# Fewer row-sum products, issued a step later, and a part of the additions moved to the vector engine, in a causal attention kernel

## The chip, the cores and the metric

The kernel runs on one core of a Trainium2 chip. The metric is the device time of one execution in microseconds (us); the median of three runs stands for a kernel. One further execution was taken with the hardware profiler; its rows are what the text reads. The engines are PE (matrix products; PEld is its weight load), DVE (the vector engine), ACT (the scalar engine), POOL (GpSimd) and SP (which issues DMAs).

## The reference

The input x has 1024 rows of 256 numbers. After a layer norm with a learned modulation there is an attention of 20 heads, then an output projection, a second layer norm, and a matrix product in simulated 8-bit floating point. What matters here is the attention:

```
scores = einsum('bhqd,bhkd->bhqk', q, k) * scale
scores = where(causal, scores, lowest)
attn   = softmax(scores, axis=-1)
out    = einsum('bhqk,bhkd->bhqd', attn, v)
```

The softmax divides by the sum of a row's exponentials. How that row sum is formed is what the change touches.

## The kernel before

The heads are handled in five groups (g = 0 to 4) of four. Queries and keys are cut into eight tiles of 128. A unit is one pair (query tile qt, key tile kt) with kt up to qt, for all four heads of a group at once: 36 units per group, 180 in all, in the order tile 0, tile 1, and so on. `LAST[qt]` is the unit of a tile's diagonal block: 0, 2, 5, 9, 14, 20, 27, 35. Every engine walks through the same list of steps, one step s for a unit, and its own code decides what it does in each. All order is written out by hand; engines wait for each other with semaphores only.

In step s the following happens, in this order on each engine:

- PE computes the scores of unit s + 2 (three products of 128 x 512, L1087, L1089 and L1092; for tiles 0 to 3 and for group 0 a fourth with the row maxima, L1095; a mask on the diagonal, L1097). In tiles 4 to 7 of groups 1 to 4 ACT writes the maxima into the scores' bank ahead of time (`seed`, L802). Then, at steps 0, 2, 5, 9, 12, 14, 17, 20, 24, 27, 31 and 35 (`BATCH_AT`), PE forms the value products of up to four units (L1120), 32 columns of the array per head. Then come the step's side pieces: maxima of score rows (kind "m", L986), projections of the next group's queries ("n0", "n1", "rl", "rh", L943 to L945), the spread of row maxima ("n", L1045), and in the last group the output projection ("y", L997) and transposes ("t", L1005). Side pieces use four banks, which DVE or ACT must have read before PE can fill them again.
- ACT forms the exponentials of unit s + 2 (`probs`, L810, seven buffers), scales row maxima (L770), rounds query parts (`round_turned`, L760, four steps after "rh"), and seeds.
- DVE normalises a tile whose row sums are there (`normalise`, L1435 and L1439) and reads the step's side pieces.
- POOL adds the exponentials of a tile's units up in `added`, one unit after the other (`add_up`, L607); it also combines the turned query halves one step after "rh" (`combine`, L582), takes their remainder five steps after it (`remainder`, L591), and in group 1 works on the gates (L616 to L628). POOL takes its work strictly in this order.
- SP moves the projected queries of the next group to their places by DMA (L466 to L479), strictly in the order "n0", high turned halves, "n1", low turned halves.

The row sums are products with a matrix of ones (L1130, `row_sums`), one set of four small products per unit or per `added` tile. In this kernel, tiles 2 to 6 add up all units but the diagonal one: a set for the diagonal block comes with its value product, and a set for `added` behind it (`added_sums`), in the step of the tile's last unit. Tile 7 adds up six units and has sets for its last two. Tile 1 adds nothing and has two sets, tile 0 has one. That makes 16 sets per group, 20 additions per group on POOL.

All tiles share one output bank, so the first value product of a tile waits until the tile before is normalised. At the start of group 4 DVE waits until every query DMA has landed (L1449 to L1452), since its buffers are used again. The lines:

```
qt, kt = UNITS[u]
number = (g + 1) * len(ADDS) + ADDS.index(u)
pool.wait_ge(exp_done, NS + g * NU + u + 1)
```

Of the kernel before, what the change touches and what calls it, by code (L numbers as in the profile page):

```python
# [10 lines left out]
ALU = mybir.AluOpType  # L11
# [4 lines left out]
NT = S // P  # L16
# [29 lines left out]

ADDED_KEYS = [qt + 1 - (2 if qt == NT - 1 else 1) for qt in range(NT)]
ADDED_TILES = [qt for qt in range(NT) if ADDED_KEYS[qt] >= 2]
# [14 lines left out]
def add_number(u):  # L63

    qt, kt = UNITS[u]
    if qt not in ADDED_TILES or kt >= ADDED_KEYS[qt]:
        return 0
    return ADDS.index(u + (kt == 0)) + 1


# [37 lines left out]
def plan():  # L108
# [9 lines left out]
    for qt in range(3):  # L118
        for i in maxima_of(qt):
# [6 lines left out]
                     ("rl", 1, 23), ("rh", 1, 25), ("n0", 1, 27), ("n1", 1, 30))  # L126
    stacked_then = (("rl", 0, 3), ("rh", 0, 5), ("n0", 0, 8), ("n1", 0, 12),
                    ("rl", 1, 20), ("rh", 1, 22), ("n0", 1, 24), ("n1", 1, 29))
    m_first = (22, 23, 24, 25, 26, 27, 27, 28, 29, 30, 31, 32, 33, 34, 34, 35)
# [4 lines left out]
    for g in range(NG):  # L134
        for i, at in zip(range(N_EARLY, len(ROWMAX)), wide_then if g else wide_first):
            put(g * NU + at, "m", g, i)
        if g > 0:
            for qt, at in zip(SEEDED, (5, 10, 15, 23)):
                put(g * NU + at, "n", g, qt)
        if g < NG - 1:  # L140
            for kind, c, at in stacked_then if g else stacked_first:
                put(g * NU + at, kind, g + 1, c)
            for i in range(N_EARLY):
                put(g * NU + (16 + i if g else m_first[i]), "m", g + 1, i)
    for at, what in ((-4, ("a", 1)), (-2, ("a", 2)), (-1, ("a", 3)), (0, ("a", 4)), (1, ("gate", 0)),
# [73 lines left out]
def build(nc, x_d, wa_d, wqT_d, wkT_d, wrope_d, wrot_d, wv_d, wo_d, fwT_d, fb_d, cols_d, wmod1_d, wmod2_d, wgate_d,  # L219
          ident_d, trig_d, tabc_d, tabs_d, tabf_d, mask_d, mask_kq_d, out_d):  # L220
    ctx = ExitStack()
    with ctx:
# [279 lines left out]
        def _(pool):  # L502
# [92 lines left out]
            def add_up(g, u):  # L595

                qt, kt = UNITS[u]
                number = (g + 1) * len(ADDS) + ADDS.index(u)
                pool.wait_ge(*front[0])
                pool.wait_ge(exp_done, NS + g * NU + u + 1)  # L600
                if kt == 1:
                    pool.wait_ge(sum_done, g * NA + ADDED_TILES.index(qt) + NA - 1)
                    sofar = probs[:, (g * NU + u - 1) % NP_, :]
                else:
                    pool.wait_ge(add_done, number)
                    sofar = added[:, qt % 2, :]
                nc.gpsimd.tensor_tensor(added[:, qt % 2, :], sofar, probs[:, (g * NU + u) % NP_, :], ALU.add).then_inc(add_done, 1)  # L607
                in_turn(add_done, number + 1)
# [23 lines left out]
            for s, pieces in STEPS.items():  # L632
                if 0 <= s < NALL and s % NU in ADDS:
                    add_up(*divmod(s, NU))
# [225 lines left out]
        def _(pe):  # L860
# [277 lines left out]
            for s, pieces in STEPS.items():  # L1138
# [4 lines left out]
                g, u = divmod(s, NU)  # L1143
                if 0 <= s < NALL:
                    for v in BATCH_AT.get(u, ()):
                        value_product(g, v)
                    if u in LAST and LAST.index(u) in ADDED_TILES:
                        added_sums(g, LAST.index(u))
                for kind, pg, i in pieces:
# [27 lines left out]
        def _(dve):  # L1177
# [229 lines left out]
            def piece(kind, g, i):  # L1407
# [18 lines left out]
                else:  # L1426
                    V.tensor_tensor(gbias[:, :], b[:, 0:HID], gate_b[:, :], ALU.mult).then_inc(side_free, 1)

            def normalise(g, qt):
                ob = out_bank(qt)  # L1430
# [12 lines left out]
            for s, pieces in STEPS.items():  # L1443
# [12 lines left out]
                if 0 <= s < NALL:  # L1456
                    if u in LAST:
                        normalise(g, LAST.index(u))
                if s - (NG - 1) * NU - Y_STEP - 2 in LAST:
# [119 lines left out]
```

## Time and profile before

| | |
|---|---|
| median of three runs | 445.69 us (443.68 to 446.08) |
| the profiled execution: its own time | 448.18 us |
| the profiled execution: span of its instructions | 446.4 us |
| PE, DVE, ACT, POOL busy, share of the span | 87%, 67%, 57%, 50% |
| row sum products (L1130) on `probs` and on `added`, PE busy | 20.7 and 12.2 us |
| additions on POOL (L607), count and busy | 100, 128.4 us |

The span runs from the first to the last instruction of the profiled execution; its own time is 1.8 us longer. Busy times of PE overlap a little, because each product is shown until its end while the next one has begun; the distance between the starts of two products is the better measure of what one costs. Idle time of an engine that nobody waits for costs nothing.

### The profile page before, as it was taken

The page shows a single profiled execution, that of the slowest core. Times are in us where ns is not written, and L with a number is a line of the kernel's source. Part 1 is how long each engine was busy: PE and PEld are TensorE (multiplying, and loading weights), DVE is VectorE, ACT ScalarE, POOL GpSimd, SP SyncE. Part 2 cuts the span into 40 slices and gives each one's busy share as a digit, 9 for nine tenths or more (in the row PEclk, how much of TensorE's full clock was granted, in tenths as well). Part 3 has the DMA queues.
Part 4 walks back from the last instruction along what each step waited for, and adds up shares of the span by engine and source line. Part 5 has one row for each costly group of instructions (what it writes and reads, how often), then busy time and mean ns, then how long its engine had stood idle before and what let it go on. Part 6 is the DMA issues. An engine that isn't in the chain of part 4 may idle for free.

```text
span 446.4 us, 9521 instructions
## 1 busy us (share of the span) xinstructions
PE 386.6 (87%) x3458; PEld 284.5 (64%) x3458; DVE 296.9 (67%) x752; ACT 252.5 (57%) x559; POOL 221.7 (50%) x193
## 2 busy tenths in 40 slices
PE   3988998999998989898999898999897999979613
PEld 3865775767776756666776676777665777656401
DVE  4577765766567867665867665867764578644567
ACT  1355343535554578794488794489792246658150
POOL 2255147246680399792285671285671134456502
PEclk9998989999999999999999999999999799999955
DMA  8990000024144044043034044034045000000002
GB/s 250 243 318 5 1 0 3 1 47 104 40 97 96 0 96 95 3 104 87 0 93 100 1 95 95 0 91 101 4 106 152 25 2 1 1 1 1 1 0 94
DMA packets 18016, 28.56 MB, mean 64 GB/s; under 512 B 3761, under 2 KB 7442, under 8 KB 17970
## 3 DMA queue, kind: packets, MB, share of 16 engines
q1 hardware_dynamic: 17538, 27.37, 24.3%
q8 instruction: 27, 0.44, 0.4%
q10 hardware_dynamic: 432, 0.59, 0.4%
q14 instruction: 19, 0.16, 0.1%
HBM read 10.12 MB, written 1.05 MB: 25 GB/s over the span
## 4 chain that ended last, share of the span: by engine, by line
PE 60%; DVE 15%; POOL 9%; ACT 6%; issue 5%; SPq 3%; DMA 1%; POOLq 0%; DVEq 0%; ACTq 0%
PE ps L986 9%; PE ps L1120 7%; PE ps L1087 7%; PE ps L1089 6%; PE ps L1092 6%; POOL added L607 5%; PE ps L997 4%; PE ps L1130 3%; PE ps L1095 3%; POOL q_full L582 2%; DVE rec L1435 2%; SPq L479 2%; ACT shift L770 2%; PE ps L943 2%; DVE row_part L1375 2%
## 5 line engine op out<-in xcount | busy, mean ns | idle before, releaser
L810 ACT ACTIVATE probs<-ps 128x512 f32<-128x512 f32 x180 | 105.7, 591 | 142.4 <-PE ps L1095 75.0
L607 POOL TENSOR_TENSOR added<-added,probs 128x512 f32<-128x512 f32 x70 | 89.9, 1285 | 21.6 <-ACT probs L810 13.3
L986 PE MATMUL ps<-k_hi,q_hi 128*128 128x512 f32 (+2 forms) x240 | 81.7, 394 | 9.3 <-DVE row_part L1375 7.3
L1372 DVE CUSTOM_DVE_ANT_0 ps<-ps,mask 128x128 f32<-128x128 f32 (+3 forms) x160 | 77.0, 500 | 13.9 <-PE ps L986 12.4
L1087 PE MATMUL ps<-q_hi,k_hi 128*128 128x512 f32 x180 | 78.9, 438 | 1.0 <-ACT ps L802 0.7
L1435 DVE RECIPROCAL rec<-ps 128x128 f32<-128x128 f32 x40 | 38.2, 956 | 56.3 <-PE ps L1130 56.3
L1089 PE MATMUL ps<-q_lo,k_hi 128*128 128x512 f32 x180 | 71.8, 399 | 0.0
L1092 PE MATMUL ps<-q_hi,k_lo 128*128 128x512 f32 x180 | 71.8, 399 | 0.0
L1375 DVE TENSOR_REDUCE row_part<-ps 128x1 f32<-128x512 f32 x80 | 54.8, 684 | 20.0 <-PE ps L986 20.0
L802 ACT ACTIVATE ps<-shift 128x512 f32<-128x512 f32 x104 | 60.8, 595 | 2.9 <-ACT shift L788 0.4
L986 PEld LDWEIGHTS ps<-k_hi,q_hi 128*128 128x128 f32 x240 | 43.2, 190 | 29.4 <-DVE row_part L1375 9.8
L607 POOL TENSOR_TENSOR added<-probs 128x512 f32<-128x512 f32 x30 | 38.5, 1285 | 46.6 <-issue 44.9
L1120 PE MATMUL ps<-probs,v_all 128*32 128x128 f32 x1440 | 54.1, 278 | 1.1 <-ACT probs L810 0.7
L770 ACT ACTIVATE shift<-neg_ident,row_max 128x128 fp32r<-128x128 f32 x160 | 50.7, 391 | 1.7 <-DVE row_max L1372 1.7
L1120 PEld LDWEIGHTS ps<-probs,v_all 128*32 128x32 f32 x1440 | 36.2, 110 | 21.9 <-issue 16.1
L1087 PEld LDWEIGHTS ps<-q_hi,k_hi 128*128 128x128 f32 x180 | 34.3, 190 | 10.9 <-ACT ps L802 4.2
L1092 PEld LDWEIGHTS ps<-q_hi,k_lo 128*128 128x128 f32 x180 | 34.4, 191 | 8.1
L582 POOL TENSOR_TENSOR q_full<-q_full 128x512 f32<-128x512 f32 x16 | 20.5, 1281 | 34.3 <-DVE q_full L1350 33.7
L1089 PEld LDWEIGHTS ps<-q_lo,k_hi 128*128 128x128 f32 x180 | 34.2, 190 | 4.1
L1095 PE MATMUL ps<-shift,ones_r 128*128 128x512 f32 x76 | 30.7, 404 | 0.0
L643 POOL TENSOR_TENSOR stat<-stat,mhalf 128x1 f32<-128x1 f32 x8 | 4.4, 554 | 48.4 <-DVE stat L1389 48.4
L591 POOL TENSOR_TENSOR q_full<-q_full 128x512 fp32r<-128x512 f32 x16 | 20.7, 1291 | 7.7 <-ACT q_full L760 6.9
(176 smaller groups left out, 563.7 us busy)
## 6 DMA issues: line engine op xcount, KB each, us to landing
q_hi<-swapped SPq DMA_DIRECT2D x32, 128.0 KB, 2.3
q_lo<-swapped SPq DMA_DIRECT2D x32, 128.0 KB, 2.4
q_hi<-q_full SPq DMA_DIRECT2D x64, 64.0 KB, 2.0
q_lo<-q_full SPq DMA_DIRECT2D x64, 64.0 KB, 2.0
wqT<-in_wqT_dram SPq DMA_DIRECT2D x5, 288.0 KB, 13.8
x<-in_x_dram SPq DMA_DIRECT2D x2, 512.0 KB, 5.4
x<-in_x_dram SPq DMA_DIRECT2D x1, 1024.0 KB, 5.2
out_dram<-oT SPq DMA_DIRECT2D x4, 256.0 KB, 2.3
```

Source lines behind the costliest of these rows:

```text
L607: nc.gpsimd.tensor_tensor(added[:, qt % 2, :], sofar, probs[:, (g * NU + u) % NP_, :], ALU.add).then_inc(add_done, 1)
L770: last = nc.scalar.activation(shift[:, qt, j, :], neg_ident[:, :], ACT.Copy, scale=row_max[:, qt, j:j + 1])
L802: nc.scalar.activation(score_bank(u), shift[:, qt, :, :], ACT.Copy).then_inc(seeded_act, 1)
L810: nc.scalar.activation(probs[:, n % NP_, :], score_bank(u), ACT.Exp, scale=SCALE).then_inc(exp_done, 1)
L986: return nc.tensor.matmul(b[:, 0:wide], q_hi[g % 2][:, j, qt * P:(qt + 1) * P], k_hi[:, k0:k0 + wide], start=True, stop=True)
L1087: nc.tensor.matmul(b, k_hi[:, keys], hi[:, :, part], start=not seeded(g, qt), stop=False, skip_group_check=seeded(g, qt))
L1089: nc.tensor.matmul(b, k_hi[:, keys], lo[:, :, part], start=False, stop=False, skip_group_check=seeded(g, qt))
L1092: last = nc.tensor.matmul(b, k_lo[:, keys], hi[:, :, part], start=False, stop=seeded(g, qt) and not masked, skip_group_check=seeded(g, qt))
L1120: last = nc.tensor.matmul(ps[VD * j:VD * (j + 1), ob, 0:P], v_all[:, kt, VD * h:VD * (h + 1)], probs[:, n % NP_, j * P:(j + 1) * P], start ...
L1372: last = V.tensor_tensor_reduce(b[:, 0:w], b[:, 0:w], mask[:, CH - w:], 1.0, LOWEST, ALU.add, ALU.max, accum_out=dst)
L1375: last = V.tensor_reduce(dst, b[:, 0:w], AX.X, ALU.max)
L1435: V.reciprocal(rec[:, qt % 2, :], ps[:, ob, P:2 * P]).then_inc(rec_done, 1)
```

## The change

Tiles 1 to 6 now add up their diagonal block too, so that each has one set of row sum products, on `added`. Tile 7 stays as it was. That makes 10 sets and 26 additions per group. For tiles 1 to 6 this set and the normalisation move to the step after the tile's last unit (`sums_due`): steps 3, 6, 10, 15, 21 and 28, right after that step's scores. In groups 0 and 4 the additions are done by DVE, ahead of everything else in its step; in groups 1 to 3 by POOL as before. The projections for groups 2 to 4 ("rl", "rh", "n0", "n1", in `stacked_then`) move three and two steps later, and the early row maxima of the next group two steps later.

```diff
-ADDED_KEYS = [qt + 1 - (2 if qt == NT - 1 else 1) for qt in range(NT)]
+ADDED_KEYS = [qt + 1 - (2 if qt == NT - 1 else 0) for qt in range(NT)]
...
+def sums_due(u):
+    if u == LAST[0] or u == LAST[NT - 1]:
+        return [LAST.index(u)]
+    return [LAST.index(u - 1)] if u - 1 in LAST[1:] else []
+
+def adds_on_vector(g):
+    return g in (0, NG - 1)
...
-    stacked_then = (("rl", 0, 3), ("rh", 0, 5), ("n0", 0, 8), ("n1", 0, 12),
-                    ("rl", 1, 20), ("rh", 1, 22), ("n0", 1, 24), ("n1", 1, 29))
+    stacked_then = (("rl", 0, 6), ("rh", 0, 8), ("n0", 0, 11), ("n1", 0, 14),
+                    ("rl", 1, 22), ("rh", 1, 24), ("n0", 1, 26), ("n1", 1, 31))
...
-                put(g * NU + (16 + i if g else m_first[i]), "m", g + 1, i)
+                put(g * NU + (18 + i if g else m_first[i]), "m", g + 1, i)
...
@@ gpsimd @@
-                if 0 <= s < NALL and s % NU in ADDS:
+                if 0 <= s < NALL and s % NU in ADDS and not adds_on_vector(s // NU):
                     add_up(*divmod(s, NU))
...
@@ tensor @@
                 if 0 <= s < NALL:
+                    if u != LAST[NT - 1]:
+                        for qt in sums_due(u):
+                            if qt in ADDED_TILES:
+                                added_sums(g, qt)
                     for v in BATCH_AT.get(u, ()):
                         value_product(g, v)
-                    if u in LAST and LAST.index(u) in ADDED_TILES:
-                        added_sums(g, LAST.index(u))
+                    if u == LAST[NT - 1]:
+                        added_sums(g, NT - 1)
...
@@ vector @@
+            def add_up(g, u):
+                qt, kt = UNITS[u]
+                number = (g + 1) * len(ADDS) + ADDS.index(u)
+                dve.wait_ge(exp_done, NS + g * NU + u + 1)
...
+                if kt == 1:
+                    dve.wait_ge(sum_done, g * NA + ADDED_TILES.index(qt) + NA - 1)
+                    sofar = probs[:, (g * NU + u - 1) % NP_, :]
+                else:
+                    dve.wait_ge(add_done, number)
+                    sofar = added[:, qt % 2, :]
+                V.tensor_tensor(added[:, qt % 2, :], sofar, probs[:, (g * NU + u) % NP_, :], ALU.add).then_inc(add_done, 1)
...
                 if 0 <= s < NALL:
-                    if u in LAST:
-                        normalise(g, LAST.index(u))
+                    if u in ADDS and adds_on_vector(g):
+                        add_up(g, u)
+                    for qt in sums_due(u):
+                        normalise(g, qt)
```

What the change does to the order of the instructions is shown at three places. The first is PE in group 2 at the end of tile 4 (steps 14 and 15). Before, the value products of the last two units, the set on `probs` and the set on `added` stand in one run of small products:

```order
L1120 MATMUL ps<-probs,v_all 32x128 x8
L1130 MATMUL ps<-probs,ones_v 32x128 x4
L1130 MATMUL ps<-added,ones_v 32x128 x4
L986 MATMUL ps<-k_hi,q_hi 128x512 x2
L1087 MATMUL ps<-q_hi,k_hi 128x512
L1089 MATMUL ps<-q_lo,k_hi 128x512
L1092 MATMUL ps<-q_hi,k_lo 128x512
L986 MATMUL ps<-k_hi,q_hi 128x512
L1045 MATMUL ps<-shift,ones_r 128x512
```

Now (line numbers are 14 higher) the set on `probs` is gone, and the set on `added` stands by itself between products that use the whole array:

```order
L1134 MATMUL ps<-probs,v_all 32x128 x8
L1000 MATMUL ps<-k_hi,q_hi 128x512 x2
L957 MATMUL ps<-qc_hi,wst_hi 128x512
L958 MATMUL ps<-qc_lo,wst_hi 128x512
L959 MATMUL ps<-qc_hi,wst_lo 128x512
L1101 MATMUL ps<-q_hi,k_hi 128x512
L1103 MATMUL ps<-q_lo,k_hi 128x512
L1106 MATMUL ps<-q_hi,k_lo 128x512
L1144 MATMUL ps<-added,ones_v 32x128 x4
L1000 MATMUL ps<-k_hi,q_hi 128x512
L1059 MATMUL ps<-shift,ones_r 128x512
```

So a run of small products is opened and closed once more per tile. The second place is POOL in group 1, steps 7 to 14. Before, the combination (L582, not shown, at step 6) stands ahead of tile 3's additions, and tile 4's three additions come after the remainder (L591), with two gate steps (L620, L622) among and behind them:

```order
L607 TENSOR_TENSOR added<-probs 128x512
L607 TENSOR_TENSOR added<-added,probs 128x512
L591 TENSOR_TENSOR q_full<-q_full 128x512 x2
L607 TENSOR_TENSOR added<-probs 128x512
L620 TENSOR_TENSOR gtmp<-gtmp 128x512
L607 TENSOR_TENSOR added<-added,probs 128x512 x2
L622 TENSOR_SCALAR gtmp<-gtmp 128x512
```

Now the combination (L594), the remainder (L603) and both gate steps (L634, L636) stand between tile 3's last addition and tile 4's last one:

```order
L621 TENSOR_TENSOR added<-probs 128x512
L621 TENSOR_TENSOR added<-added,probs 128x512 x2
L594 TENSOR_TENSOR q_full<-q_full 128x512 x2
L621 TENSOR_TENSOR added<-probs 128x512
L634 TENSOR_TENSOR gtmp<-gtmp 128x512
L621 TENSOR_TENSOR added<-added,probs 128x512 x2
L603 TENSOR_TENSOR q_full<-q_full 128x512 x2
L636 TENSOR_SCALAR gtmp<-gtmp 128x512
L621 TENSOR_TENSOR added<-added,probs 128x512
```

Tile 3's additions are free of the combination, and tile 4's have moved behind everything. The third place is POOL in group 2 around tile 6 (steps 22 to 29). Before, the combination is followed by three additions, and the set on `added` is issued at step 27:

```order
L607 TENSOR_TENSOR added<-probs 128x512
L607 TENSOR_TENSOR added<-added,probs 128x512
L582 TENSOR_TENSOR q_full<-q_full 128x512 x2
L607 TENSOR_TENSOR added<-added,probs 128x512 x3
L591 TENSOR_TENSOR q_full<-q_full 128x512 x2
```

Now it is followed by two additions, and the set is issued at step 28:

```order
L621 TENSOR_TENSOR added<-probs 128x512
L621 TENSOR_TENSOR added<-added,probs 128x512 x3
L594 TENSOR_TENSOR q_full<-q_full 128x512 x2
L621 TENSOR_TENSOR added<-added,probs 128x512 x2
L621 TENSOR_TENSOR added<-probs 128x512
L603 TENSOR_TENSOR q_full<-q_full 128x512 x2
```

The combination has moved two steps, the tile's row sums only one.

## Rows read from the trace of the kernel before

**Rows 1.** Windows: us of the stretch, busy us (instructions) per engine, clock, DMA.

```profile
40.00:132.00 92.00, 87.69 (x706) 65.49 (x707) 59.98 (x148) 43.02 (x102) 44.82 (x36) 0.96 0.14 34
132.00:200.50 68.50, 62.66 (x623) 45.06 (x621) 48.98 (x126) 49.23 (x108) 45.53 (x39) 1.00 0.28 66
343.90:388.00 44.10, 42.10 (x343) 31.68 (x344) 33.03 (x90) 21.26 (x44) 15.44 (x16) 0.92 0.07 23
388.00:426.00 38.00, 29.13 (x296) 21.07 (x295) 19.34 (x43) 18.10 (x34) 20.46 (x20) 1.00 0.00 1
```

**Rows 2.** PE's waits, 132 to 334 us: total us, times, longest.

```profile
PE ps L1045 <- ACT shift L770: 4.4, 3, 1.5
PE ps L1130 <- POOL added L607: 3.6, 4, 2.2
```

**Rows 3.** PE's waits, 334 to 426 us, same columns.

```profile
PE ps L1130 <- POOL added L607: 4.2, 4, 1.3
PE ps L986 <- DVE row_part L1375: 3.0, 1, 3.0
PE ps L1045 <- ACT shift L770: 1.5, 1, 1.5
```

**Rows 4.** Timeline of PE, group 3: start us, us, instruction.

```profile
330.20 0.40 PE L1092 MATMUL ps<-q_hi,k_lo 128*128 128x512 f32 x1
330.53 1.08 PE L1120 MATMUL ps<-probs,v_all 128*32 128x128 f32 x32
331.54 0.50 PE L986 MATMUL ps<-k_hi,q_hi 128*128 128x512 f32 x1
331.87 0.40 PE L1087 MATMUL ps<-q_hi,k_hi 128*128 128x512 f32 x1
```

**Rows 5.** Timeline of PE, end of group 1.

```profile
203.93 0.40 PE L1130 MATMUL ps<-probs,ones_v 128*32 128x128 f32 x8
204.15 0.40 PE L1130 MATMUL ps<-added,ones_v 128*32 128x128 f32 x8
```

**Rows 6.** Timeline of POOL, group 2, tile 6: combination and its last addition.

```profile
251.82 2.64 POOL L582 TENSOR_TENSOR q_full<-q_full 128x512 f32<-128x512 f32 x2 [1.49 <-DVE q_full L1350]
...
257.45 1.28 POOL L607 TENSOR_TENSOR added<-added,probs 128x512 f32<-128x512 f32 x1 [0.17 <-ACT probs L810]
```

**Rows 7.** Timeline of PE, group 2: first scores of units 24, 26, 30; tile 6's sums.

```profile
248.23 0.39 PE L1087 MATMUL ps<-q_hi,k_hi 128*128 128x512 f32 x1
...
252.82 0.39 PE L1087 MATMUL ps<-q_hi,k_hi 128*128 128x512 f32 x1
...
259.26 0.40 PE L1130 MATMUL ps<-added,ones_v 128*32 128x128 f32 x8
...
259.87 0.39 PE L1087 MATMUL ps<-q_hi,k_hi 128*128 128x512 f32 x1
```

**Rows 8.** Timeline of PE, group 2: first scores of units 10 and 17.

```profile
222.94 0.50 PE L1087 MATMUL ps<-q_hi,k_hi 128*128 128x512 f32 x1 [0.23 <-ACT ps L802]
...
236.78 0.39 PE L1087 MATMUL ps<-q_hi,k_hi 128*128 128x512 f32 x1
```

**Rows 9.** Groups by line and shape: busy us, mean ns, idle before.

```profile
L607 POOL TENSOR_TENSOR added<-added,probs 128x512 f32<-128x512 f32 x70 | 89.9, 1285 | 21.6 <-ACT probs L810 13.3 <-POOL added L607 6.6 <-POOL wo L628 0.6
L622 POOL TENSOR_SCALAR gtmp<-gtmp 128x512 f32<-128x512 f32 x1 | 1.5, 1493 | 0.1
L620 POOL TENSOR_TENSOR gtmp<-gtmp 128x512 f32<-128x512 f32 x1 | 1.3, 1282 | 0.1
L1364 DVE TENSOR_TENSOR q_lo<-q_full,q_hi 128x512 fp32r<-128x512 f32 x2 | 1.4, 688 | 0.0
```

**Rows 10.** Timeline of all engines near the end of the program.

```profile
439.29 1.27 POOL L666 TENSOR_TENSOR oT<-oT,x 128x512 f32<-128x512 f32 x1 [14.42 <-DVE oT L1512]
...
439.84 1.26 DVE L1516 TENSOR_TENSOR oT<-oT,x 128x512 f32<-128x512 f32 x1
```

**Rows 11.** Timelines of SP, DVE and PE at the start of group 4.

```profile
326.55 5.21 SPq L479 DMA_DIRECT2D q_hi<-q_full  x8
...
342.09 0.69 DVE L1452 TENSOR_REDUCE amax<-fwT 128x1 f32<-128x512 f32 x1 [3.04 <-DMA q_lo<-q_full]
...
344.61 1.01 PE L986 MATMUL ps<-k_hi,q_hi 128*128 128x512 f32 x2 [3.03 <-DVE row_part L1375]
```

More of the change, by code:

```diff
@@ L600, in add_up @@
                 pool.wait_ge(exp_done, NS + g * NU + u + 1)
+                if g == 1 and u == ADDS[0]:
+                    pool.wait_ge(add_done, number)
                 if kt == 1:
@@ L1427, in piece @@
                     V.tensor_tensor(gbias[:, :], b[:, 0:HID], gate_b[:, :], ALU.mult).then_inc(side_free, 1)
+            def add_up(g, u):
+                qt, kt = UNITS[u]
+                number = (g + 1) * len(ADDS) + ADDS.index(u)
+                dve.wait_ge(exp_done, NS + g * NU + u + 1)
+                if g == NG - 1 and u == ADDS[0]:
+                    dve.wait_ge(add_done, number)
[3 more added lines that the diff above has]
+                else:
+                    dve.wait_ge(add_done, number)
+                    sofar = added[:, qt % 2, :]
+                V.tensor_tensor(added[:, qt % 2, :], sofar, probs[:, (g * NU + u) % NP_, :], ALU.add).then_inc(add_done, 1)
             def normalise(g, qt):
```

## The prediction

> **What bounds the kernel now.** I read the windows first, one stretch per group, because one share over the whole span hides that the groups have different limits. In group 0 PE is busy 87.7 of 92 us, in group 1 62.7 of 68.5 us, and in the first part of group 4 42.1 of 44.1 us [rows 1]. Only the last part of group 4 leaves room: 29.1 of 38 us. So PE's own work counts nearly one to one, and what PE waits for counts in full. The second view is therefore the list of PE's waits. In groups 1 to 3 it waits 3.6 us in four places for POOL's additions and 4.4 us in three places for scaled maxima from ACT [rows 2]. In group 4 it waits 4.2 us for additions, 1.5 us for ACT, and 3.0 us once for DVE [rows 3]. The third view is the timeline, from which the price of each small thing is read.
>
> **The products that go.** Sets of row sums fall from 16 to 10 per group, 30 in all. Two sets in one run start 0.22 us apart [rows 5]. 30 x 0.22 = 6.6 us less.
>
> **The runs that come.** The set on `added` now stands by itself, at six steps per group that have no value products, so 30 runs of small products are opened and closed more than before. The timeline prices that: from the last wide product before a run of four value products to the second wide product behind it is 331.87 - 330.20 = 1.67 us [rows 4]. Four small products at 0.22 make 0.88, two wide ones at 0.23 make 0.46; 0.33 us is left for entering and leaving. 30 x 0.33 = 9.9 us more. The Trainium skill, in TensorEngine Tiling (Array Packing), Key Properties, says that a change of the tiling mode drains TensorE; the trace agrees with 0.33 us per run. By a count of sets alone this part of the change would bring 6.6 us, by the rule and the row together it costs 3.3 us. The bound below is 0 per run, if PE would have waited there anyway; 9.9 is the bound above, and I take it, since PE is 91% busy or more in the stretches where most of these runs stand, all but the last part of group 4 [rows 1].
>
> **The waits for POOL in groups 1 to 3.** The 3.6 us of before come from the combination, which waits for DVE and holds tile 3's additions behind it; it moves behind tile 3, so I let all 3.6 go. But it moves in front of the next tile. Tile 4: work behind "rh" at step 8 is the combination, three additions, the remainder and one addition, 2.7 + 4 x 1.45 + 2.7 = 11.2 us (an addition takes 1.285 and starts 0.17 later than the one before ends [rows 9, 6]). It can start about 3.2 us after the step (scores 0.7, two maxima 0.4, "rh" 0.7, DVE 1.3). From step 8 to step 15 PE took 236.78 - 222.94 = 13.8 us [rows 8], and the sums come 0.8 us later: 14.6 against 14.4, just in time. In group 1 two gate steps of 1.28 and 1.49 us [rows 9] stand in the same queue: about 2.7 us late. Tile 6: before, the combination started 3.6 us after step 22, and the third addition behind it ended at 258.73, half a microsecond ahead of the sums at 259.26 [rows 6, 7]. Now "rh" comes at step 24, behind a batch of four value products: 252.82 + 0.7 + 1.2 + 0.7 + 1.4 = 256.8. With 2.7 for the combination and 2 x 1.45 for two additions the last one ends at 262.4, while PE reaches the sums of step 28 at 259.87 + 0.7 = 260.6: 1.8 us late, in each of three groups. Together 2.7 + 3 x 1.8 = 8.1 us. Below, the bound is 0, if DVE or ACT hold PE up by as much anyway. I take 6.5, nearer the upper end, since the order on POOL is fixed.
>
> **The waits for ACT.** PE's 4.4 us at L1045 (step 23) arise because ACT scales the next group's first early maxima just ahead. These come two steps later now. But group 4, which has no early maxima, shows the same wait of 1.5 us [rows 3], so the gain lies between 0 and 4.4; I take half, 2.2 us.
>
> **Group 4's waits for POOL.** The additions leave POOL, whose queue is blocked there by the statistics of the output tiles: 4.2 us go [rows 3].
>
> **The DMAs at the start of group 4.** SP works in order. It starts the high turned halves at 326.55, once ACT has rounded them, and needs until DVE is let go at 342.09, after a wait of 3.04 us; PE waits 3.03 us for DVE in turn [rows 11]. "rh" of group 3 moves from step 22 to 24, the rounding with it, and all of SP's queue behind it. Four steps there take 259.87 - 252.82 = 7.05 us [rows 7], so two take 3.5. Nothing in the queue gets shorter, and group 4 does not start later by itself, so 3.5 us are added to DVE's and PE's wait. What is late next is everything on DVE: normalisation, maxima, side banks. Bounds: 2, if group 3 ends later for other reasons, and 5, if PE, whose mean granted clock in the stretch behind this wait is 0.92 against 1.00 in group 1 [rows 1], is at the lower level longer.
>
> **The additions on DVE.** 52 at 0.69, from an addition of the same size with both inputs in SBUF [rows 9], make 36 us of DVE time. In group 0 that is 18 us into 92 - 60 = 32 idle us; in the first part of group 4 15 additions or 10.3 us into 11.1 idle us, in the last part 7.6 into 18.7 [rows 1]. What hides them is DVE's waiting for PE; if that cover is gone, an addition holds up the side pieces behind it, and PE the sums. I take 1.4 us, the price of two that are exposed, and keep 0 and 10 as ends. An addition that meets POOL takes longer: 1.26 us for the one shape that did [rows 10]. The Trainium skill, in SBUF — State Buffer, 🔬 SBUF: two separate sides, calls the port pair of the two engines an exclusive lock, held for a whole instruction by a DVE operation with two SBUF inputs against a GpSimd operation that reads SBUF; the trace agrees, since the two rows end 0.54 us apart, close to what a DVE addition takes by itself. By the lock, with POOL left 19 us of 92 busy in group 0 (44.8 less 20 x 1.285), 26 additions would wait 0.21 x 0.64 each, 3.5 us more of DVE time, and still fit the 32 idle us; by the plain 0.69 nothing is added. The sum stays the same.
>
> **The sum.** -6.6 + 9.9 - 3.6 + 6.5 - 2.2 - 4.2 + 3.5 + 1.4 = +4.7 us. The profiled execution took 448.18 us, so 452.9; the median of the runs lies 2.5 us below that execution, so the forecast for the median is 445.69 + 4.7 = 450.4 us, 1.1% slower. About 0.5%, 2.2 us, is what a measurement of this kernel can tell from no change.
>
> **The rivals.** *POOL is in time.* If DVE reads "rh" sooner than I think, the combination starts earlier and the 6.5 us do not arise: 443.9 us. For it speaks that the move by two or three steps frees DVE in the steps before; against it that the old queue had only half a microsecond to spare. *The lone runs are free.* If PE would have waited at steps 3, 6, 10, 15, 21 and 28 for banks or exponentials anyway, the 9.9 us vanish: 440.5 us, faster by over 1%. The point at which it decides: PE needs 0.33 us of idle time right at each of these steps. For it speaks that ACT and DVE are busy over 70% in group 1; against it that the waits I found are in other steps. *DVE becomes the bound in groups 0 and 4.* In the first part of group 4 DVE would be 43.3 of 44.1 us busy; with operations that must wait for PE in between, most of 10.3 us is exposed: 450.4 - 1.4 + 9 = 458 us. For it speaks the fill, against it that DVE's waits before were for PE.
>
> **How the numbers follow.** My case, 0.45: 447 to 454 us, one fifth of that within 0.5%. POOL in time, 0.25: 443.9, half of it faster by over 0.5% and half not to be told. Lone runs free, 0.12: faster. DVE the bound, 0.18: slower. Faster 0.12 + 0.12 = 0.24; same 0.13 + 0.09 = 0.22; slower 0.36 + 0.18 = 0.54. The range, 440.5 to 457, leaves out a little at both ends.
>
> **What the new profile would show.** Runs of one set by themselves, with 0.33 us around them; PE waiting for POOL's additions at step 15 of group 1 and step 28 of groups 1 to 3, and nowhere in group 4; DVE let go for group 4 some 3.5 us later against the end of group 3; PE's wait at L1045 shorter; few waits of PE for DVE's additions in groups 0 and 4. I am wrong if PE's waits in groups 1 to 3 shrink, if the additions on DVE come too late often, or if group 4 gets shorter by clearly more than 1 us.

## The result, and the profile after

The changed kernel takes 452.69 us (median of 15 runs, 446.13 to 457.34), the kernel before 447.98 us in the same runs (15, 443.60 to 451.82). The ratio is 1.0085 with a 95% interval of 1.0044 to 1.0126: slower, by 0.9%. Medians here and below are over all runs, while the ratios leave out runs over 1.5% above their kernel's fastest, 7 of 15 here, so the two can differ by up to 1.2%. The profiled execution has a span of 448.5 us against 446.4.

The windows of the changed kernel, one per group and the two parts of group 4, with the columns of [rows 1]:

```profile
42.40:133.90 91.50, 88.03 (x659) 63.15 (x659) 77.14 (x168) 42.97 (x102) 22.99 (x17) 0.97 0.15 34
133.90:207.80 73.90, 65.58 (x574) 45.59 (x573) 51.40 (x131) 50.12 (x108) 53.42 (x44) 0.95 0.26 61
207.80:274.80 67.00, 62.19 (x571) 42.90 (x571) 47.28 (x119) 48.90 (x104) 43.15 (x35) 1.00 0.27 64
274.80:343.10 68.30, 63.51 (x571) 44.08 (x571) 47.33 (x119) 48.98 (x105) 45.26 (x36) 0.98 0.27 63
352.00:396.00 44.00, 41.54 (x320) 30.05 (x321) 40.10 (x105) 21.35 (x45) 6.18 (x8) 1.00 0.08 25
396.00:426.00 30.00, 26.09 (x270) 18.93 (x268) 22.79 (x51) 18.00 (x34) 6.34 (x7) 1.00 0.00 1
```

Group 1 takes 73.9 us, where it took 68.5. From first score to first score, groups 0, 2 and 3 change by -0.6, -0.1 and +2.3 us, and from the first score of group 4 to the end of the span the time falls by 7.5 us. Ahead of group 0 there are 2.5 us more, and the setup has a stretch of 3.4 us at the lower clock, from 24.8 us on, that the trace before has not. PE's waits in groups 1 to 3 (us in total, times, longest), to be held against [rows 2]:

```profile
PE ps L1144 <- POOL added L621: 9.7, 6, 3.2
PE ps L1000 <- DVE row_part L1393: 5.9, 3, 2.1
PE ps L1059 <- ACT shift L784: 1.3, 3, 0.4
```

and in group 4, against [rows 3]; no wait for POOL is left there:

```profile
PE ps L1000 <- DVE row_part L1393: 2.7, 1, 2.7
PE ps L1059 <- ACT shift L784: 1.2, 1, 1.2
```

The four longest of the six waits for POOL are these sets on `added` in PE's timeline; the first is step 15 of group 1, the others step 28 of groups 1, 2 and 3:

```profile
174.56 0.42 PE L1144 MATMUL ps<-added,ones_v 128*32 128x128 f32 x8 [3.23 <-POOL added L621]
...
199.06 0.44 PE L1144 MATMUL ps<-added,ones_v 128*32 128x128 f32 x4 [2.37 <-POOL added L621]
...
267.48 0.32 PE L1144 MATMUL ps<-added,ones_v 128*32 128x128 f32 x4 [1.67 <-POOL added L621]
...
334.21 0.32 PE L1144 MATMUL ps<-added,ones_v 128*32 128x128 f32 x4 [1.70 <-POOL added L621]
```

Behind the first, PE's products follow each other at 0.43 us instead of 0.23:

```profile
175.92 0.63 PE L1101 MATMUL ps<-q_hi,k_hi 128*128 128x512 f32 x1
176.35 0.63 PE L1103 MATMUL ps<-q_lo,k_hi 128*128 128x512 f32 x1
176.78 0.63 PE L1106 MATMUL ps<-q_hi,k_lo 128*128 128x512 f32 x1
```

That is the level of 1.2 GHz. It lasts 3.4 us there, and again from 198.9 and from 335.4 us on, around the waits that end at 199.06 and 334.21. Work that goes on at half the clock loses half of that by estimate, 1.7 us each time.

To see where PE's time in groups 0 to 3 went, I took every distance between the starts of two neighbouring rows of PE, less what the products of the row need (0.2325 us per 512 columns, 0.22 per set), and put the rest down to what stands there. After, the products themselves need 5.3 us less, by the count of 24 sets. Before and after, entering and leaving runs of small products takes 13.7 us for 47 runs and 24.0 for 71; waits for POOL 4.3 and 10.7; waits for ACT 9.0 and 4.1; waits for DVE 7.7 and 9.0. So the new runs (+10.3, lower clock included) cost more than the removed products bring, ACT's waits give back 4.9, and what decides is that the waits for POOL grow by 6.4. The terms add up to 7.8 us; groups 0 to 3 are 7.0 us longer.

### The profile page after: what moved, and what is told of

Read it like the earlier page. It is cut to its first block, busy times and chain, and to the rows that moved or that the text cites. A ratio compares the mean times of both kernels' runs of the same rounds, so it can differ in the third digit from the quotient of the medians.

```text
span 448.5 us, 9102 instructions
## 1 busy us (share of the span) xinstructions
PE 390.2 (87%) x3218; PEld 278.6 (62%) x3218; DVE 331.2 (74%) x804; ACT 255.6 (57%) x559; POOL 199.0 (44%) x171
## 4 chain that ended last, share of the span: by engine, by line
PE 59%; DVE 17%; POOL 11%; issue 6%; ACT 3%; DMA 1%; SPq 1%; POOLq 0%; DVEq 0%; ACTq 0%
PE ps L1000 9%; PE ps L1134 8%; PE ps L1101 7%; PE ps L1106 7%; PE ps L1103 7%; POOL added L621 5%; PE ps L1011 4%; PE ps L1109 3%; POOL q_full L594 3%; PE ps L1144 3%; DVE ps L1390 2%; DVE row_part L1393 2%; POOL q_full L603 2%; PE ps L957 2%; DVE rec L1468 2%
## 5 line engine op out<-in xcount | busy, mean ns | idle before, releaser
L1000 PE MATMUL ps<-k_hi,q_hi 128*128 128x512 f32 (+2 forms) x240 | 84.4, 404 | 9.7 <-DVE row_part L1393 8.6
L1390 DVE CUSTOM_DVE_ANT_0 ps<-ps,mask 128x128 f32<-128x128 f32 (+3 forms) x160 | 77.6, 497 | 14.6 <-PE ps L1000 13.4
L621 POOL TENSOR_TENSOR added<-added,probs 128x512 f32<-128x512 f32 x57 | 73.4, 1287 | 16.5 <-ACT probs L824 10.4
L1106 PE MATMUL ps<-q_hi,k_lo 128*128 128x512 f32 x180 | 72.7, 404 | 0.0
L1393 DVE TENSOR_REDUCE row_part<-ps 128x1 f32<-128x512 f32 x80 | 54.8, 686 | 14.7 <-PE ps L1000 14.5
L1000 PEld LDWEIGHTS ps<-k_hi,q_hi 128*128 128x128 f32 x240 | 42.3, 191 | 31.3 <-DVE row_part L1393 11.6
L1134 PE MATMUL ps<-probs,v_all 128*32 128x128 f32 x1440 | 52.7, 277 | 1.2 <-ACT probs L824 0.7
L621 POOL TENSOR_TENSOR added<-probs 128x512 f32<-128x512 f32 x21 | 27.1, 1290 | 38.4 <-issue 18.8
L594 POOL TENSOR_TENSOR q_full<-q_full 128x512 f32<-128x512 f32 x16 | 22.1, 1382 | 49.5 <-DVE q_full L1368 48.9
L657 POOL TENSOR_TENSOR stat<-stat,mhalf 128x1 f32<-128x1 f32 x8 | 6.4, 805 | 62.6 <-DVE stat L1407 62.6
L1109 PE MATMUL ps<-shift,ones_r 128*128 128x512 f32 x76 | 30.5, 401 | 0.0
L1460 DVE TENSOR_TENSOR added<-added,probs 128x512 f32<-128x512 f32 x38 | 28.5, 751 | 0.5
```

Source lines behind the costliest of these rows:

```text
L1000: return nc.tensor.matmul(b[:, 0:wide], q_hi[g % 2][:, j, qt * P:(qt + 1) * P], k_hi[:, k0:k0 + wide], start=True, stop=True)
L1106: last = nc.tensor.matmul(b, k_lo[:, keys], hi[:, :, part], start=False, stop=seeded(g, qt) and not masked, skip_group_check=seeded(g, qt))
L1134: last = nc.tensor.matmul(ps[VD * j:VD * (j + 1), ob, 0:P], v_all[:, kt, VD * h:VD * (h + 1)], probs[:, n % NP_, j * P:(j + 1) * P], start ...
L1390: last = V.tensor_tensor_reduce(b[:, 0:w], b[:, 0:w], mask[:, CH - w:], 1.0, LOWEST, ALU.add, ALU.max, accum_out=dst)
L1393: last = V.tensor_reduce(dst, b[:, 0:w], AX.X, ALU.max)
```

## Experiments

The forecast's theory was that the change is slow by two things: the lone runs, and POOL's combination, which the moved projections put in front of tiles 4 and 6. The rival to the first was that lone runs are free. A rival to the second formed on the way: that the additions of the diagonal blocks, with group 1's gate steps, make POOL late wherever the combination stands. Each kernel was compared with the kernel before on the same chip.

**The split alone.**

```diff
 kernel before
+ additions of groups 0 and 4 on DVE (`adds_on_vector`, the DVE `add_up`)
```

> The kernel before, with one part of the change: the additions of groups 0 and 4 are done by DVE. Row sums, their step, the query projections and the early maxima stay as before. My sum has -4.2 us for POOL's additions in group 4 and +1.4 us for the additions on DVE: about 3 us faster than before, ratio 0.993, no wait of PE for additions in group 4. If DVE becomes the bound in groups 0 and 4, these groups get longer and the ratio is 1.00 or more.

Measured: 443.90 against 445.77 us, ratio 0.995 (0.992 to 0.999). As expected: the waits for POOL in group 4 are gone, those of groups 1 to 3 stay as in [rows 2], 3.6 us in four places. PE waits for none of the additions on DVE. But the time falls by 2.1 us (0.6 to 3.7), not by the 4.2 of the waits, so it is not shown that the additions cost nothing.

**The sums a step later, alone.**

```diff
 kernel before
-    if u in LAST and LAST.index(u) in ADDED_TILES: added_sums(...)
+    for qt in sums_due(u): added_sums(g, qt)      # ahead of the value products
```

> The kernel before, with one part of the change: the set on the added tile (tiles 2 to 6) and the normalisation stand a step later, so 25 runs of small products are opened and closed more, while no addition and no set is added or taken away. If a run by itself costs 0.33 us of PE, 25 x 0.33 = 8.3 us come, and POOL gets a step more, so that its 3.6 us of waits in groups 1 to 3 and most of 4.2 us in group 4 go: +0.5 to +3 us, ratio 1.001 to 1.007. If lone runs are free, only the waits go: -6 to -8 us, ratio 0.984.

Measured: 440.96 against 445.77 us, ratio 0.990 (0.986 to 0.994). This was a miss: faster, with 25 lone runs more. The distances tell a part of it. In groups 0 to 3 the runs cost 20.8 us instead of 13.7, 0.35 for each of the 20 more, so the price stands. Against them stand waits: for POOL 3.0 us less, for ACT 2.4, for DVE 2.2. These 7.6 us just pay for the runs; in group 4 the waits for POOL fall by 3.2 more, against five runs. That accounts for some 2 of the 4.4 us gained, and the rest is not found in waits. POOL gains by having a step more. What changed on DVE is seen in its own waits. In groups 1 to 3, before:

```profile
DVE rec L1435 <- PE ps L1130: 30.3, 21, 4.7
```

and with the sums a step later:

```profile
DVE rec L1468 <- PE ps L1144: 14.0, 9, 5.2
```

The normalisation stands ahead of DVE's side pieces, and DVE waited in it for sums that PE formed at the end of a long run. A step later the sums come first in the step, and DVE waits half as long. It waits more for PE's side pieces instead (L1372 and L1375 17.0 us before, L1390 and L1393 30.5 us now): it is there before they are formed, and what PE waits for comes earlier.

**The second chunk's projections back at their old steps.**

```diff
 changed kernel
-("rl", 1, 22), ("rh", 1, 24), ("n0", 1, 26), ("n1", 1, 31)
+("rl", 1, 20), ("rh", 1, 22), ("n0", 1, 24), ("n1", 1, 29)
```

> The changed kernel with the second set of query projections (and so the combination on POOL that stands in front of tile 6's additions) back at steps 20, 22, 24 and 29; the first set stays three steps later. If it is the place of this combination in POOL's queue that makes PE wait at step 28, the three waits there (2.37, 1.66 and 1.70 us) are gone or under 0.5 us, the waits for additions in groups 1 to 3 fall from 9.7 to about 4 us, and with the spells of the lower clock behind two of them the time falls 6 to 9 us below the changed kernel's. If POOL simply has too many additions, the waits come back elsewhere and the time stays within 2 us of the changed kernel's.

Measured: 453.10 against 445.77 us, ratio 1.005 (1.000 to 1.010). The waits at step 28 did not go; they are 2.67, 2.08 and 2.04 us. POOL at tile 6 of group 2, first in the changed kernel:

```profile
258.32 1.29 POOL L621 TENSOR_TENSOR added<-added,probs 128x512 f32<-128x512 f32 x1 [0.79 <-ACT probs L824]
261.97 2.66 POOL L594 TENSOR_TENSOR q_full<-q_full 128x512 f32<-128x512 f32 x2 [2.37 <-DVE q_full L1368]
264.71 1.29 POOL L621 TENSOR_TENSOR added<-added,probs 128x512 f32<-128x512 f32 x1
266.16 1.27 POOL L621 TENSOR_TENSOR added<-added,probs 128x512 f32<-128x512 f32 x1 [0.17 <-POOL added L621]
```

and with the projections back:

```profile
256.24 2.66 POOL L594 TENSOR_TENSOR q_full<-q_full 128x512 f32<-128x512 f32 x2 [3.00 <-DVE q_full L1368]
258.97 1.31 POOL L621 TENSOR_TENSOR added<-added,probs 128x512 f32<-128x512 f32 x1
260.45 1.29 POOL L621 TENSOR_TENSOR added<-added,probs 128x512 f32<-128x512 f32 x1 [0.17 <-POOL added L621]
261.92 1.28 POOL L621 TENSOR_TENSOR added<-added,probs 128x512 f32<-128x512 f32 x1 [0.17 <-POOL added L621]
263.37 1.26 POOL L621 TENSOR_TENSOR added<-added,probs 128x512 f32<-128x512 f32 x1 [0.17 <-POOL added L621]
```

Two or four additions stand behind the combination, and in both POOL has waited 2.4 to 3.0 us for DVE ahead of it. PE's wait is no shorter. So moving this set back by itself does not help. It does not settle what the place of the combination does at tile 6, though, since the first set stays three steps late, and DVE waits for its transfers here before it may read "rl":

```profile
252.01 0.69 DVE L1367 TENSOR_TENSOR q_full<-ps,tab_cos 128x512 f32<-128x512 f32 x1 [1.22 <-DMA q_lo<-q_full]
```

The combination starts 8.7 us after the first score that PE issues in step 20. With both sets and the maxima at their old steps, in the kernels below, it is 7.7 us, and PE's wait is 0.5 us.

**As that, with group 1's gate steps away from tile 4.**

```diff
 kernel of the experiment before
-GATE_STEPS = [NU + u for u in (4, 6, 11, 13, 15, 17, 20, 22, 23, 26, 27)]
+GATE_STEPS = [NU + u for u in (0, 1, 2, 3, 4, 5, 6, 7, 16, 22, 29)]
```

> As the run before (second set of projections back by two steps), and besides the gate steps of group 1 on POOL moved from steps 4 to 27 to steps 0 to 7, 16, 22 and 29, where its queue has room. If the gate steps in front of tile 4's last addition make the wait of 3.23 us at step 15 of group 1, that wait falls to about 0.4 us as in groups 2 and 3, and the time lies another 3 to 5 us lower (the wait and the spell of the lower clock behind it): about 440 to 443 us, faster than both kernels. If the wait is made by the combination and the remainder alone, it stays at 3 us.

Measured: 449.81 against 445.77 us, ratio 1.006 (1.003 to 1.010). The wait at step 15 fell from 3.21 to 0.38 us, so the gate steps caused it. The time is a miss: 440 to 443 us were expected. PE now waits 3.2 us for DVE at step 1 of group 1, where it was 2.1, the clock is at 1.2 GHz for 6.8 us from 139.7 on, and group 1 takes 74.1 us as before. What DVE does ahead of that wait are two operations on the next group's weights. In the kernel before, where POOL has nothing there, in the experiment before, where it has the addition of tile 1's diagonal block, and now:

```profile
139.16 0.76 DVE L1303 TENSOR_TENSOR wst_lo<-w_abs,wst_hi 96x256 fp32r<-96x256 f32 x2 [0.85 <-ACT wst_hi L716]
```

```profile
136.70 1.40 DVE L1321 TENSOR_TENSOR wst_lo<-w_abs,wst_hi 96x256 fp32r<-96x256 f32 x2 [0.85 <-ACT wst_hi L730]
```

```profile
136.34 2.47 DVE L1321 TENSOR_TENSOR wst_lo<-w_abs,wst_hi 96x256 fp32r<-96x256 f32 x2 [0.85 <-ACT wst_hi L730]
```

Beside the last stand an addition and a gate step of POOL:

```profile
135.84 1.29 POOL L621 TENSOR_TENSOR added<-probs 128x512 f32<-128x512 f32 x1 [5.29 <-ACT probs L824]
137.21 1.33 POOL L634 TENSOR_TENSOR gtmp<-gtmp 128x512 f32<-128x512 f32 x1
```

The gate step makes DVE's pair 1.07 us longer, and PE's wait as much. So POOL's work can hold PE up where PE does not wait for POOL, by making an operation of DVE longer.

**Four kernels that take the rest apart.** Later sums and the split in all of them but the last, which has no split; with and without the diagonal additions, with and without the moves.

```diff
 later sums and the split: changed kernel
-(2 if qt == NT - 1 else 0)      # diagonal additions out
+(2 if qt == NT - 1 else 1)
  and stacked_then, 16 + i as before   # moves out
 with the moves: as that, stacked_then and 18 + i as in the changed kernel
 moves undone: changed kernel, stacked_then and 16 + i as before
 no split: as "moves undone", adds_on_vector(g) is False
```

> The kernel before with two parts of the change only: sums and normalisation of tiles 2 to 6 a step later, and the additions of groups 0 and 4 on DVE. No diagonal additions, every projection and early maximum where it was. Both theories: the two gains, 0.990 and 0.995 when each was run alone, add up, since one lies mainly in groups 1 to 3 and the other in group 4: ratio 0.983 to 0.988, 438 to 440 us, and no wait of PE for POOL of more than 1 us. Rival to that: both remove the same 4.2 us of waiting in group 4, and the ratio stays at 0.990 or above.

> As the kernel with later sums and the split, with the projections and the early maxima moved two and three steps later too; still no diagonal additions. Theory of the additions (the diagonal additions on POOL are what makes PE wait in groups 1 to 3; the moves alone are harmless): same time as that kernel within 0.5%, the wait at step 28 absent or under 0.5 us, since one addition of 1.45 us less stands behind the combination. Theory of the moves (they put POOL's combination in front of tiles 4 and 6, whatever is added): waits of some 1 us or more at step 15 of group 1 and step 28 of groups 1 to 3 remain, and the ratio is 1.0% or more above that kernel.

> The changed kernel with every projection and early maximum back at its old step; the diagonal additions, the later sums and the split stay. Theory of the additions: 6 additions of 1.45 us more per group on POOL keep it late, waits of PE for POOL of 5 us or more in groups 1 to 3 in all, ratio 1.000 to 1.010. Theory of the moves: no such waits at steps 15 and 28, 30 sets of 0.22 us less than the kernel with later sums and the split: ratio 0.97 to 0.985.

> The kernel before with the sums a step later and the diagonal additions, all on POOL, nothing moved, no split. Theory of the additions: against the kernel with later sums alone (0.990) the 30 sets of 0.22 us less are eaten up by waits for POOL: 0.995 to 1.010, with POOL waits in group 4 of 4 us or more. Theory of the moves: the 30 sets of 0.22 us come on top, 0.975 to 0.985.

Measured against 447.12 us:

| later sums, and | median us | ratio (95%) |
|---|---|---|
| split | 440.71 | 0.985 (0.981 to 0.989) |
| split, moves | 440.19 | 0.986 (0.981 to 0.991) |
| split, diagonal additions | 450.20 | 1.000 (0.995 to 1.005) |
| diagonal additions, no split | 458.45 | 1.025 (1.020 to 1.030) |

The theory of the additions holds in the first three; in the last its sign does, but 1.025 is above the 0.995 to 1.010 that it gave. Without them the moves cost nothing, and PE's waits for POOL in groups 1 to 3 with the split, without the moves, are

```profile
PE ps L1144 <- POOL added L621: 0.9, 2, 0.6
```

With the diagonal additions and every projection at its old place, they are

```profile
PE ps L1144 <- POOL added L621: 9.1, 7, 2.5
```

Now they stand at steps 10, 15 and 28 of group 1 (2.3, 2.5 and 2.0 us), and at 0.7 us or less in groups 2 and 3; the kernel without the split has the same seven. So the total is as in the changed kernel, but the places are not: at step 28 of groups 2 and 3 PE waits 1.7 us with diagonal additions and moves, 0.5 without the moves, and not at all without the additions. It takes both there. Whether the moves cost time on top of the additions is not settled: the changed kernel's ratio is 1.009, this one's 1.000, and the intervals touch. Six additions per group more cost 1.5% in all, although 30 sets of sums go with them. Without the split, group 4 has 6.1 us of these waits in five places as well, and the time is 2.5% above that with it, 11 us, of which these waits are 6: that is why the split belongs to the diagonal additions. The first kernel of the table is faster than both kernels of this case, by 1.5% against the one before; in its groups 1 to 3 PE's granted clock is 1.00 throughout and PE is busy 188.9 of 198.7 us.

**Runs of value products cut in two.**

```diff
 kernel before, groups 0 to 3
-for v in batch: value_product(g, v)
+for v in batch[:len(batch) // 2]: value_product(g, v)
+piece(*pieces[0])
+for v in batch[len(batch) // 2:]: value_product(g, v)
```

> The kernel before, nothing left out, but 41 runs of value products in groups 0 to 3 are cut in two by the first side piece of their step, one or three wide products. Price of 0.33 us for each run as in the forecast: 41 x 0.33 = 13.5 us more, ratio 1.030. Rival, that a run behind wide products is nearly free, as the kernel with later sums let suppose (25 runs more and yet 1.0% less): ratio 0.995 to 1.010.

Measured: 461.24 against 447.26 us, ratio 1.031 (1.026 to 1.037): 14.0 us for 41 runs, 0.34 each. The price of the forecast, read from one place in the trace [rows 4], holds for the whole kernel. A lone set in the kernel with later sums and the split shows it once more:

```profile
235.23 0.40 PE L1106 MATMUL ps<-q_hi,k_lo 128*128 128x512 f32 x1
235.56 0.42 PE L1144 MATMUL ps<-added,ones_v 128*32 128x128 f32 x8
235.91 0.50 PE L1000 MATMUL ps<-k_hi,q_hi 128*128 128x512 f32 x1
236.25 0.40 PE L1059 MATMUL ps<-shift,ones_r 128*128 128x512 f32 x1
```

From the wide product ahead to the second one behind, 1.02 us pass; two wide products and a set need 0.68, so 0.34 is left.

**The gate steps in group 0.**

```diff
 changed kernel
-GATE_STEPS = [NU + u for u in (4, 6, 11, 13, 15, 17, 20, 22, 23, 26, 27)]
+GATE_STEPS = [8, 10, 12, 14, 16, 18, 20, 22, 24, 26, 28]
```

> The changed kernel with POOL's eleven gate steps in group 0, where the split has freed POOL, and not in group 1. Theory that the gate steps in POOL's queue make group 1 longer (74.0 us against 67.0 in group 2): the waits of 3.2 and 2.4 us at its steps 15 and 28 fall to the 0.4 and 1.7 us of groups 2 and 3, and with them at least one of the two stretches at half clock behind them; group 1 becomes 67 to 69.5 us long, ratio 0.993 to 1.000. Rival: group 1 is long for its place behind group 0, not for the gates: waits and ratio stay, 1.005 to 1.012.

Measured: 447.49 against 447.26 us, ratio 0.998 (0.994 to 1.002), 1.0% below the changed kernel's ratio. PE's waits for POOL in groups 1 to 3:

```profile
PE ps L1144 <- POOL added L621: 6.2, 6, 1.7
```

Group 1 takes 70.4 us instead of 74.0, a little more than expected: the waits went as foreseen, but two stretches at 1.2 GHz are still in it, one of them behind the wait at step 28. So the gates carry what group 1 has of these waits above the other groups. The 1.7 us per group that remain are those for which it takes the diagonal additions and the moves.

**The diagonal additions on DVE in groups 1 to 3.** Once with the gates in group 1, once in group 0; the projections at their old steps.

```diff
 changed kernel, moves undone; DVE, in the step of the tile's diagonal block
 for n, (kind, pg, i) in enumerate(pieces): piece(kind, pg, i)
+if u in ADDS and u in LAST and g not in (0, NG - 1):
+    add_up(g, u)
```

> The changed kernel with every projection and early maximum at its old step, and the diagonal additions of groups 1 to 3 on DVE, behind its side pieces, in place of POOL. Theory that the addition costs only because POOL does it (1.285 us each, in line): the waits for POOL of 9.1 us fall below 3 us, the 30 sets of 0.22 us less show, ratio 0.965 to 0.980. Rival, that one chain through two engines is no faster, since DVE now stands still until POOL is through: DVE's side pieces come late, PE waits for them or for the additions by 5 us or more, ratio 0.990 to 1.010.

> As the kernel with the diagonal additions of groups 1 to 3 on DVE, with the gate steps of POOL in group 0 too. Theory of POOL's queue: with neither gates nor diagonal additions in it, no wait of PE for POOL above 1 us is left in groups 1 to 3, ratio 0.960 to 0.975, faster than every kernel so far. Rival: the same as with the gates in group 1, within 0.3%.

Measured: 456.62 and 456.57 against 447.26 us, ratios 1.023 (1.018 to 1.028) and 1.023 (1.018 to 1.028). Both of my expectations failed. The second rival held; of the first the waits did, but 1.023 is above its 0.990 to 1.010. PE's waits in groups 1 to 3, with the gates in group 1:

```profile
PE ps L1142 <- DVE added L1456: 22.2, 18, 2.2
```

All 18 diagonal additions are late. One of them, DVE, POOL and PE in turn:

```profile
183.06 0.70 DVE L1388 CUSTOM_DVE_ANT_0 ps<-ps,mask 128x512 f32<-128x512 f32 x1 [1.56 <-PE ps L998]
...
185.52 0.69 DVE L1456 TENSOR_TENSOR added<-added,probs 128x512 f32<-128x512 f32 x1
```

```profile
180.39 1.29 POOL L619 TENSOR_TENSOR added<-added,probs 128x512 f32<-128x512 f32 x1 [0.17 <-POOL added L619]
...
186.43 1.27 POOL L619 TENSOR_TENSOR added<-probs 128x512 f32<-128x512 f32 x1 [3.94 <-DVE added L1456]
```

```profile
186.26 0.54 PE L1142 MATMUL ps<-added,ones_v 128*32 128x128 f32 x8 [1.86 <-DVE added L1456]
```

POOL had its part ready at 181.68. DVE stood still for PE until 183.06 and then read side pieces until 185.52, with the addition behind them, and PE wants it right behind the next scores. POOL waits as well, 3.94 us, since it may not begin the next tile first. So it isn't POOL's duration that matters here, but what stands ahead of the addition in DVE's queue. Whether the addition at the head of DVE's step, as in groups 0 and 4, would be in time was not tried.

## Why the prediction came out, and where its steps missed

The forecast was 4.7 us slower; the medians differ by 4.7 and the ratio says 3.8 (2.0 to 5.6). That the sum is right is partly luck, since misses of both signs cancel.

- **The products that go: right.** 24 of the 30 sets, 5.3 us of the 6.6, fall to groups 0 to 3 and are gone there; the price of 0.22 us was not measured anew.
- **The runs that come: right.** 0.33 us each was forecast, 0.34 and 0.35 measured. The Trainium skill says in TensorEngine Tiling (Array Packing), Key Properties, that a change of the tiling mode drains TensorE; the runs agree, with 14.0 us for 41 runs. The rival of free lone runs falls.
- **The new waits for POOL: right in place, too small, and in part right in their cause.** Worked out were 2.7 us at step 15 of group 1 and 1.8 at step 28 of three groups, 8.1, of which I took 6.5. Measured were 3.2 and 2.4, 1.7, 1.7, and 0.4 twice at step 15, 9.7 in all. At step 28 of groups 2 and 3 the account holds: the 1.7 us need both the moves and the additions. In group 1 the gates do most, as I had it for step 15, but the moves are not needed: its waits are 5.6 us, 6.7 with the moves undone and 2.1 with the gates in group 0.
- **POOL's additions beside DVE: not counted.** At step 1 of groups 1 to 3 PE's wait for DVE grows from 1.5, 1.3 and 1.3 us to 2.1, 2.0 and 1.9, 1.9 us in all. It does so in every kernel here with diagonal additions on POOL, by the longer pair of operations shown above, and not in the two of the table without them.
- **The old waits of 3.6 us: gone, for another reason.** I said that the combination moves behind tile 3. In the kernel with later sums and the split, without any move, 0.9 us are left: it is the later step that gives POOL the time.
- **What I didn't count: the later step's gain on DVE.** The later step makes the kernel 1.0% faster by itself, its lone runs included. In the changed kernel DVE's waits for sums fall from 30.3 to 20.4 us only.
- **The waits for ACT: too small a gain.** -2.2 was half of the bound; L1059 against L1045 fell from 4.4 to 1.3 us, and by 0.3 in group 4.
- **Group 4's waits for POOL: right.** 4.2 us went.
- **The DMAs at the start of group 4: the step that failed.** I said that "3.5 us are added to DVE's and PE's wait". That wait is now 2.7 us, not 3.03 + 3.5:

```profile
351.18 0.69 DVE L1485 TENSOR_REDUCE amax<-fwT 128x1 f32<-128x512 f32 x1 [2.72 <-DMA q_lo<-q_full]
```

  The transfers are later, but by half of what I said: DVE is let go 76.3 us after the first score of group 3, where it was 74.6. And group 3 itself is 2.3 us longer, with the wait at 334.21 and the lower clock behind it, and hides them: the lower bound's condition. What the later transfers cost is seen against the kernel with the second set back at its old steps. Its group 3 is as long (68.3 us both), DVE is let go after 74.6 us again, and PE's wait is 0.9 us instead of 2.7: 1.9 us. Why it is half of the 3.5 is not taken apart.
- **The additions on DVE: hidden as far as waits show.** PE waits for none of them; the time of the split alone does not exclude a cost like 1.4 us. They are longer than the 0.69 I took, above all the ones that begin a tile (mean ns behind the bar):

```profile
L1460 DVE TENSOR_TENSOR added<-added,probs 128x512 f32<-128x512 f32 x38 | 28.5, 751 | 0.5
L1460 DVE TENSOR_TENSOR added<-probs 128x512 f32<-128x512 f32 x14 | 13.1, 937 | 0.2 <-DVE swapped L1339 0.2
```

  41.6 us instead of 36, with DVE busy 40.1 of 44 us in the first part of group 4, and still no wait of PE for them. The rival that DVE becomes the bound falls. What makes them longer is POOL: the 30 that overlap none of its operations take 0.68 to 0.69 us each, the 22 that do up to 1.78, and of the 14 that begin a tile 5 meet it, for 1.40 us on average. One of these, and POOL's remainder beside it:

```profile
128.60 1.78 DVE L1460 TENSOR_TENSOR added<-probs 128x512 f32<-128x512 f32 x1
```

```profile
128.54 2.98 POOL L603 TENSOR_TENSOR q_full<-q_full 128x512 fp32r<-128x512 f32 x2 [2.29 <-ACT q_full L774]
```

  In group 0 such meetings make 5.7 us, where the prediction worked out 3.5 by the lock.
- **The clock: not foreseen.** In this trace three new waits for POOL go with 3.4 us at 1.2 GHz each, by estimate 1.7 us lost per wait. On the other side [rows 1]'s low clock in group 4, 6.8 us at 1.2 GHz from 343.9 on, is absent after. Half of it, 3.4 us, is as much as group 4 gained beyond its 4.2 us; but other things change there too, such as a wait of 2.6 us for DVE near its end that is gone and six runs that have come, so this is an estimate.

## What to carry to other kernels

Taking work from an engine that is busy (PE) and giving it to one that is idle half the time (POOL) pays only if the receiver's queue has room just ahead of the place where its result is waited for; count what stands in that queue between the last input and the wait, not its share of busy time. A result that is asked for one step later can be worth more than the work saved, because the engine that consumes it stops blocking its own queue. Price the parts of a bundled change apart: here two parts gain 1.5% together, and a third takes that away. And look at what runs beside moved work, too: two operations on POOL made a pair of DVE's three times as long.

## What the runs showed of the hardware

The stretches at 1.2 GHz are not a fixed property of a program. The kernel with later sums and the split and the one with the moves besides don't differ ahead of group 1, yet the same 3.4 us of group 0 are granted 0.67 in one and 1.00 in the other:

```profile
62.90:66.30 3.40, 3.40 (x16) 2.46 (x16) 3.19 (x6) 0.48 (x2) 1.76 (x2) 0.67 0.00 0
```

```profile
62.90:66.30 3.40, 3.40 (x15) 2.09 (x13) 2.10 (x5) 2.09 (x5) 2.96 (x2) 1.00 0.00 0
```

Group 0 took 92.2 and 89.1 us. The Trainium skill, in TensorE: Matmul & The Clock Gate, Part 1, says of a kernel's start that the number of products at the lower clock varies from run to run of one kernel; the traces show the like in mid-kernel, with 3 us between these two. So spans of single profiled executions are read here to some 3 us at best, which is why the verdicts rest on ratios and on PE's waits. Nor does the length of a wait decide alone: 1.70 us at 334.21 was followed by the lower clock, 1.67 us at 267.48 was not, and in the kernel with the second set back waits of 2.67, 2.08 and 2.04 us were not either.
